# Graph network kernel: a new order of the work inside a group, and the summing matrix built by another instruction

**Trace summary.** How to read it: one execution, slowest core, us unless ns; L and a number is a source line. 1 busy time by engine, 2 the same in 40 slices (tenths; PEclk the granted TensorE clock), 3 DMA queues, 4 the chain that set the end, 5 groups by cost and what they waited for, 6 DMA issues and landing times.

```text
span 2456.3 us, 48345 instructions
## 1 busy us (share of the span) xinstructions
PE 2339.2 (95%) x13864; PEld 1963.5 (80%) x13864; DVE 2285.4 (93%) x5593; ACT 1891.9 (77%) x4364; POOL 1575.3 (64%) x1614
## 2 busy tenths in 40 slices
PE   1699999999999999999999999889999999999997
PEld 1377888888887788888888888778888888888886
DVE  6699999999998899999999999979999999999997
ACT  0488999999998899999999999756666666666665
POOL 0466666666665666666666666557777777777775
PEclk8899999999999999999999999999999999999999
DMA  6387566666677765566665566545555555554442
GB/s 123 91 248 227 190 194 194 189 199 194 190 189 169 179 197 189 190 197 194 193 197 190 189 193 198 174 145 155 154 158 155 154 152 152 151 149 145 141 131 63
DMA packets 229982, 422.52 MB, mean 172 GB/s; under 512 B 48642, under 2 KB 153346, under 8 KB 229448
## 3 DMA queue, kind: packets, MB, share of 16 engines
q1 hardware_dynamic: 177656, 323.30, 44.2%
q0 software_dynamic: 51200, 94.10, 13.1%
q10 hardware_dynamic: 864, 2.01, 0.6%
HBM read 248.54 MB, written 181.85 MB: 175 GB/s over the span
## 4 chain that ended last, share of the span: by engine, by line
PE 35%; POOL 34%; issue 26%; DVE 2%; DMA 1%; ACT 0%; POOLq 0%; ACTq 0%; SPq 0%; DVEq 0%
PE psum L1288 14%; POOL work L515 8%; POOL slot_ix L515 8%; POOL node_slot L520 8%; PE psum L1321 7%; POOL work L569 5%; POOL work L559 4%; PE psum L1174 4%; PE psum L1312 3%; PE psum L1275 2%; PE psum L1302 2%; PE psum L1277 2%; DMA rel_sb<-in_rel 1%; PE psum L1193 1%; PE psum L1162 0%
## 5 line engine op out<-in xcount | busy, mean ns | idle before, releaser
L1162 PE MATMUL psum<-root_hi,ht_lo 128*128 128x256 f32 x1568 | 495.0, 316 | 13.2 <-ACT psum L647 13.1
L999 DVE SCALAR_TENSOR_TENSOR work<-work,psum 128x1024 f32<-128x1024 f32 x400 | 486.5, 1216 | 0.5 <-PE psum L1174 0.5
L559 POOL TENSOR_TENSOR work<-work 128x512 f32<-128x512 f32 x200 | 207.7, 1039 | 410.8 <-DVE work L999 410.7
L1162 PE MATMUL psum<-root_lo,ht_hi 128*128 128x256 f32 x1568 | 437.5, 279 | 0.0
L1162 PE MATMUL psum<-root_hi,ht_hi 128*128 128x256 f32 x1568 | 436.6, 278 | 0.0
L667 ACT ACTIVATE zg<-zg,nb_d,rs_d 128x256 f32<-128x256 f32 (+1 forms) x784 | 425.6, 591 | 0.7 <-DVE nb_d L866 0.7
L1288 PE MATMUL psum<-root_sb,work 128*128 128x256 f32 x1600 | 380.5, 381 | 3.8 <-ACT work L760 3.8
L1162 PEld LDWEIGHTS psum<-root_hi,ht_lo 128*128 128x128 f32 x1568 | 295.4, 188 | 78.0 <-ACT psum L647 57.2
L1148 PE MATMUL psum<-xt_hi,root_lo 128*128 128x512 f32 (+1 forms) x784 | 311.0, 397 | 19.3 <-DVE xt_lo L826 15.7
L1288 PEld LDWEIGHTS psum<-root_sb,work 128*128 128x128 f32 x1600 | 289.7, 191 | 35.4 <-ACT work L760 4.0
L1148 PE MATMUL psum<-xt_hi,root_hi 128*128 128x512 f32 (+1 forms) x784 | 310.6, 396 | 0.0
(11 more groups left out here) (115 smaller groups left out, 5542.9 us busy)
## 6 DMA issues: line engine op xcount, KB each, us to landing
xg<-in_x SPq DMA_DIRECT2D x195, 512.0 KB, 4.8
out_y<-zg SPq DMA_DIRECT2D x195, 512.0 KB
src_rows<-work SPq DMA_DIRECT2D x200, 128.0 KB, 3.9
agg<-work SPq DMA_DIRECT2D x200, 128.0 KB, 3.9
work<-src_rows SPq DMA_DIRECT2D x200, 128.0 KB, 2.2
work<-agg SPq DMA_DIRECT2D x200, 128.0 KB, 2.1
trow<-typ_slots SPq DMA_DIRECT2D x16, 600.0 KB, 5.7
work<-in_x,src_sb POOLq DMA_INDIRECT x200, 4.6
```

The costliest lines, as they stand in the source:

```text
L559: nc.gpsimd.tensor_tensor(four[:, :, 0:2], four[:, :, 0:2], four[:, :, 2:4], ALU.add).then_inc(ea.half, 1)
L999: nc.vector.scalar_tensor_tensor(out_ap, four, scalar, w_ap, op, ALU.mult).then_inc(e.prod, 1)
L1162: last = nc.tensor.matmul(psum[0:m, ZB, a * D:(a + 1) * D], part[:, b, j, t * m:(t + 1) * m], root[:, j, :], start=False, stop=(a == 1 and ...
```

**Old kernel.**

| what | value |
|---|---|
| time, median of 3 runs | 2457.54 us (2456.27 to 2459.05) |
| the profiled execution's own time | 2458.44 us |
| its span in the profile | 2456.3 us |
| TensorE busy | 2339.2 us (95%) |
| VectorE busy | 2285.4 us (93%) |
| ScalarE busy | 1891.9 us (77%) |
| GpSimd busy | 1575.3 us (64%) |
| mean traffic of the DMA queues | 172 GB/s |

**Task.**

```python
def rgcn_layer(x, src, dst, edge_type, W, root, bias):
    xj = x[src]
    out = x @ root + bias                       # [N, 256] @ [256, 256]
    for r in range(16):
        mask = (edge_type == r)
        s = segment_sum(xj * mask[:, None], dst, N)
        h = s / maximum(segment_sum(mask, dst, N), 1)[:, None]
        out = out + einsum('nbi,bio->nbo', h.reshape(N, 64, 4), W[r]).reshape(N, 256)
    return out

h = relu(rgcn_layer(x, ..., W1, root1, bias1))
y = layernorm(x + rgcn_layer(h, ..., W2, root2, bias2))
```

**Change tried.** On VectorE the summing matrix is made by `tensor_scalar` with two columns as its scalars, where it was a `scalar_tensor_tensor` whose second source was a column broadcast to a tile. Both stages call this function. In the dense stage the order within a group changes on all engines: the matrix is built before the messages of its chunk; the aggregation stands ahead of the chunk's weights on TensorE; ScalarE starts with the carry rows, copies the aggregate earlier, does both normalisations in a row, and seeds layer 2 of the next group before the second relu; GpSimd adds pairs before the next gather; the load of x is issued before the store of y. Fifteen loads and markings of edge types, which came in the first groups one after the other, come in every tenth group.

```diff
@@ -52,6 +52,7 @@
 PIECES = -(-SL // 512)
 TYPE_PIECES = 16
 TROW = SLOTS // TYPE_PIECES
+TYPE_STEPS = [10 * k - 8 for k in range(1, TYPE_PIECES)]
 SUM_BANKS = (1, 4, 5, 6)
 assert SINGLE + PAIRED + ALONE == NG + 1
 assert TROW * TYPE_PIECES == SLOTS
@@ -339,14 +340,14 @@
 
             def step(g, ns, late):
                 before, g4 = g.plus(-1), g.plus(4)
-                if g.i is None and 0 < g.at and g.at + 1 < TYPE_PIECES:
-                    type_load(g.at + 1)
+                if g.at - 1 in TYPE_STEPS[:-1]:
+                    type_load(TYPE_STEPS.index(g.at - 1) + 2)
                 for n in ns:
                     src_store(n)
+                if not past(g4):
+                    x_load(g4, size(g4))
                 if g.at > 0:
                     y_store(before, size(before))
-                if not past(g4):
-                    x_load(g4, size(g4))
                 for n in late:
                     agg_store(n)
                 if g.i is None and g.at == NG + 1 - ALONE:
@@ -576,9 +577,9 @@
                     ns = ()
                 for n in ns:
                     add_halves(Idx(n))
+                    add_pairs(Idx(n))
                     if n + A_LEAD < NCH:
                         src_gather(Idx(n + A_LEAD))
-                    add_pairs(Idx(n))
                 while slots_done < min(2 * NCH, 2 * (k + 1) + (k + 1) // 6):
                     (slot_scatter if slots_done < NCH else slot_gather)(Idx(slots_done % NCH, None, 8))
                     slots_done += 1
@@ -687,28 +688,27 @@
 
             def step(g, ns, late):
                 before, g1, g2, g3 = g.plus(-1), g.plus(1), g.plus(2), g.plus(3)
-                if not past(g1):
-                    seed(g1, 1, size(g1))
+                for n in late[0:1]:
+                    carry_rows(n)
                 if g.at > 0:
                     deviation(before, size(before))
                 seed_z(g, 1, size(g))
                 if not past(g1):
                     relu(g1, 0, size(g1))
+                for n in late[0:1]:
+                    aggregate_copy(n)
+                if not past(g1):
+                    seed(g1, 1, size(g1))
                 if g.at > 0:
                     normalise(before, 0, size(before))
-                for n in late[0:1]:
+                    normalise(before, 1, size(before))
+                for n in late[1:2]:
                     carry_rows(n)
-                if g.at > 0:
-                    normalise(before, 1, size(before))
                 if not past(g1):
+                    seed_z(g1, 0, size(g1))
                     relu(g1, 1, size(g1))
-                    seed_z(g1, 0, size(g1))
-                for n in late[0:1]:
-                    aggregate_copy(n)
                 if not past(g2):
                     seed(g2, 0, size(g2))
-                for n in late[1:2]:
-                    carry_rows(n)
                 if not past(g3):
                     high_x(g3, 0, size(g3))
                     high_x(g3, 1, size(g3))
@@ -983,9 +983,8 @@
                 b = n.at % 2
                 if n.at >= 2:
                     dve.wait_ge(e.agg, n.times(1, -1))
-                nc.vector.scalar_tensor_tensor(smat[:, b, :], reach[:, :], col(start_sb, n.n),
-                                               col(inv_sb, n.n).broadcast_to([P, P]), ALU.is_ge,
-                                               ALU.mult).then_inc(e.smat, 1)
+                nc.vector.tensor_scalar(smat[:, b, :], reach[:, :], col(start_sb, n.n), col(inv_sb, n.n), ALU.is_ge,
+                                        ALU.mult).then_inc(e.smat, 1)
 
             def messages(e, n, row, scalar, op):
 
@@ -1025,20 +1024,19 @@
                 if more:
                     low_h(g1, 0, size(g1))
                 add_x(g, 1, size(g))
+                for n in ns:
+                    suffix_matrix(ea, n)
                 for n in ns[0:1]:
                     chunk_messages(n)
                 if more:
                     low_h(g1, 1, size(g1))
-                if len(ns) > 1:
-                    suffix_matrix(ea, ns[0])
-                    chunk_messages(ns[1])
+                for n in ns[1:2]:
+                    chunk_messages(n)
                 statistics(g, 1, size(g))
-                if g.i is None and g.at + 1 < TYPE_PIECES:
-                    mark_types(g.at + 1)
+                if g.at in TYPE_STEPS:
+                    mark_types(TYPE_STEPS.index(g.at) + 1)
                 before_moments(g)
                 moments(g, size(g))
-                for n in ns[-1:]:
-                    suffix_matrix(ea, n)
 
             mark_runs()
             scan_forward()
@@ -1212,13 +1210,13 @@
                 g1, g3 = g.plus(1), g.plus(3)
                 if not past(g1):
                     layer1(g1, 0, size(g1))
+                for n in late[0:1]:
+                    aggregate(n)
                 for n in ns[0:1]:
                     chunk_weights(n)
                 layer2(g, 1, size(g))
                 if not past(g1):
                     layer1(g1, 1, size(g1))
-                for n in late[0:1]:
-                    aggregate(n)
                 if not past(g3):
                     transpose_x(g3, 0, size(g3))
                     transpose_x(g3, 1, size(g3))
```

**Outcome.** New time over old: 1.0148, so slower.

| | before | after |
|---|---|---|
| time, median | 2456.9 us (4 runs) | 2492.84 us (4 runs) |
| after / before | | 1.0148, 95% interval 1.0131 to 1.0166 |
| profiled execution's own time, span | 2458.44, 2456.3 us | 2491.13, 2488.9 us |
| VectorE busy over the span | 2285.4 us | 2252.0 us |

The changed kernel is 1.5% slower, some 36 us.

The account below looks back on a forecast made before the run. TensorE was taken to set the pace in both stages, so only gaps in its stream could be won. 2457.5 - 14 - 3 - 3 = about 2438 us, rounded up to 2441 us, range 2412 to 2478.

Parts of the forecast that it names:

- The first step that failed: Dense stage, TensorE's wait for the layer 2 seed: about 0.07 of 0.19 us per group kept, about 14 us.
- The second step that failed: Dense stage total: the per-group gain of about 0.07 us was taken over 196 groups, about 14 us.
- That the edge stage would give nothing: Edge-only stage: TensorE is the limit there, so the shorter summing matrix on VectorE was counted as zero gain.
- That the matrix would take 0.3 us or less: VectorE's summing matrix, both stages: from 0.63 us (dense) and 0.34 us (edge) to 0.3 us or less, shortening nothing.
- The 3 us from marking the types: Dense stage: VectorE's freed slack absorbs part of the marking cost in 15 groups, guessed 0.2 us each, 3 us.
- the 3 us from the earlier load of x: TensorE's weight load waits 11.6 us for rows of x; loading x before storing y takes 3 us back.
- one way to a slower kernel: Dense stage: a ScalarE loop becomes the limit, 0.3 us over 7.52 per group, adding 59 us: 2516 us; slower given 0.22.
- Its first reason: ScalarE, start of each group: the carry rows now come first and wait for GpSimd's sums; no size of its own.
- both normalisations ahead of the relu: ScalarE, dense groups: both normalisations run before the relu that TensorE needs next; no size of its own.

**Why the prediction was wrong.**

**The main cause of the 36 us** is that the new order makes TensorE wait for work of ScalarE, and VectorE's low part behind it, in two kinds of group. In the seven groups that take two chunks of edges, ScalarE's carry rows of the second chunk stand ahead of the seed (the bias that ScalarE writes before TensorE adds layer 2 to it) and of the relu that TensorE needs next, and wait for GpSimd's sums of a chunk that was begun in the same group: up to 3.1 us of standstill, two-chunk groups of 12.6 to 13.1 us instead of 9.8, and 22.5 us more over the end of the dense stage. With this one call put back behind the relu and the seeds, 17.9 of those 22.5 us were gone from the trace and the median fell from 2492.84 to 2480.28 us. The rest, 11.9 us in the traces, is what the groups with one chunk lost, mostly by lasting 7.60 us each instead of 7.52.

**The first step that failed: of TensorE's wait of 0.19 us per group for the seed of layer 2, about 0.07 us would be kept, 14 us in all.** The wait itself was read rightly: the seed now stands ahead of the relu, and TensorE's 169 waits for it became 20. That relu, low part and second half of layer 2 would then follow each other closely was also seen, but its size was guessed, and it gave back more than the wait: plain groups (those with one chunk) became 0.08 us longer, not 0.07 us shorter. The runs split this in two. First, with the aggregation moved away, TensorE has only the transposes and half of layer 2 to do between the end of layer 1 and the need for the low part, and that is over before relu and low part are. From the first transpose to the second matmul of the half that needs the low part it took 1.86 us; with the aggregation put back at this place it took 1.71 us, and plain groups fell from 7.52 to 7.34 us. These 0.18 us per group are about as much as was won. Second, the aggregate copy stands in ScalarE's unbroken row of work ahead of the same relu and adds 0.08 us: with it moved behind the relu plain groups fell from 7.60 to 7.52 us.

**The second step that failed, and the larger one: the sum left out the groups with two chunks.** It multiplied one plain group by 196. The seven others are 4% of the groups, and they carried two thirds of the loss, 22.5 of 34.4 us in the traces.

**That the edge stage would give nothing held.** TensorE is busy for all of 300 us there before and after, and what follows the dense stage took 841.6 us before and 841.5 after.

**That the matrix would take 0.3 us or less, and that this shortens nothing: the second half held.** The instruction took 0.34 us in both stages. With the instruction alone changed the ratio to before was 0.9994 (0.9981 to 1.0007). Its 0.63 us in the dense stage came for the most part from what ran beside it. GpSimd's second sum of a chunk began right behind a gather while the matrix still ran; there the new form took 0.57 us. At its new place, where GpSimd is mostly idle, it took 0.34 us. With the matrix moved back to the end of VectorE's list, but the sum now ahead of the gather, it ran beside the gather and took 0.32 us. So it is the sum that lengthens the matrix, and the gather alone does not. The Trainium skill, page "SBUF — State Buffer", section "Who interferes with whom", states that a VectorE instruction with two SBUF inputs contends with a GpSimd instruction that reads SBUF, and so does one in a mode that uses both ports for its one input. The old form beside the sum agrees; which ports the new form uses no run shows.

**The 3 us from marking the types and the 3 us from the earlier load of x did not come.** A marking lengthened its group by 8.35 - 7.53 = 0.82 us before and, over the three groups that it touches, by 8.57 + 7.37 + 7.67 - 3 x 7.60 = 0.81 us after. From 300 to 1600 us the waits of TensorE's weight load for x fell from 11.6 to 7.7 us, but VectorE now waited 6.6 us for stores of y, which it had not done before. The stretch of some 32 groups in which transfers come late lost 12.9 us before and 12.6 us after, and about 2.4 of the 12.6 us are three markings that now fall into it; the other kernels with the new order lost 17.3 to 27.5 us there, so these traces show no gain.

**The prediction named one way to a slower kernel**, that a loop through ScalarE becomes the limit. That happened, with 0.08 us per group instead of the 0.3 us it supposed. Its first reason, the carry rows at the head of each group waiting for GpSimd, showed as waits of 0.35 us in the plain groups; by the timeline they cost nothing, since the relu behind them had to wait for layer 1 anyway. The second, both normalisations ahead of the relu, was part of the loop.

What stays open: in every trace some 12 to 27 us are lost between groups 72 and 104 (markings included) to late transfers of x and, in all five kernels with the new order, to stores of y that have not finished when VectorE wants their buffer (6.6 to 16.6 us; the two kernels with the old order have no such wait). Whether the new order of load and store is the reason was not tried. Neither were GpSimd's new order and the spread of the markings undone alone.

**What to carry to other kernels.**

When engines meet in fixed lists, price a reordering by what is left between a producer and its consumer: the call that moved away may have been the work that covered someone else's latency (here 0.43 us of aggregation had covered 0.18 us of waiting; put back, it took the time from 1.0031 of the kernel before to 0.9920). Go through the rare forms of the loop body, too: a call of ScalarE that costs nothing with one chunk waited 3.1 us, with two, for something begun in the same pass. And where matmul ends are modelled, look for gaps in the spacing of the starts, since the busy share and the list of waits can hide them.

**What the runs showed of the hardware.**

In the two-chunk groups TensorE stood still for 2.15 us. Of its next six matmuls of 256 columns the last five started 0.11 to 0.12 us apart; then it waited another 0.28 us, and from 1587.63 to 1588.48 us they started 0.21 to 0.22 us apart. The windows of the kernel after show the granted clock (PEclk, third from the right) for this stretch and for four stretches of the length of a group, each from the start of GpSimd's sums for one group's first chunk to that of the next group:

```profile
1585.00:1592.00 7.00, 5.71 (x23) 4.79 (x24) 4.54 (x15) 4.58 (x11) 3.76 (x5) 0.76 0.45 168
...
1558.07:1570.65 12.58, 9.21 (x53) 6.99 (x54) 8.36 (x21) 7.61 (x17) 5.38 (x7) 1.00 0.46 148
1570.65:1583.29 12.64, 10.34 (x53) 8.44 (x54) 8.37 (x21) 7.63 (x17) 5.39 (x7) 0.86 0.51 143
1583.29:1596.38 13.09, 10.51 (x53) 8.40 (x54) 8.45 (x21) 7.68 (x17) 5.39 (x6) 0.87 0.48 140
1596.38:1609.48 13.10, 10.53 (x53) 8.27 (x54) 8.45 (x21) 7.68 (x17) 5.39 (x7) 0.87 0.46 144
```

Full clock is 2.4 GHz and the lower level 1.2 GHz; a mean between them is a mix of both. Before the change, and with the carry rows put back, the two-chunk groups ran at 1.00. The lower clock is a small part of their extra 3 us: the stretch that ran wholly at full clock took 12.58 us, against 9.78 us before the change, and those with the lower level in them took up to 0.5 us more. The Trainium skill, page "TensorE: Matmul & The Clock Gate", section "HAM oscillation — how this bites in real kernels", describes a matmul kernel whose waits between short bursts of matmuls bring the engine back to the lower clock. The trace agrees in that the lower clock came behind the wait, in three of these four stretches; the wait was for ScalarE here.

In the edge stage, where the matrix runs beside no sum of GpSimd, the old form averaged 343 ns and the new one 340 ns on 128 x 128 f32: replacing the second tile source by a column made the instruction itself no shorter there.
